# A gated delta-rule block on eight cores: GpSimd's short filter held back, statistics by halves of the tokens, sections of v turned on TensorE instead of through DRAM, and ScalarE's first product taken ahead of the long path

### What does this kernel compute?

```python
v = _short_conv(hidden_states @ Wv.T, vconv_w).reshape(B, L, H, -1)
delta, _S = _delta_rule(tr(q), tr(k), tr(v), jnp.swapaxes(beta, 1, 2))
short = _fir_conv(v, fir_short_w)
longp = _fir_conv(v, fir_long_w)
paths = (short, longp, delta, v)
gate_in = jnp.concatenate([hidden_states] + [stats(p) for p in paths], -1)   # mean and variance of each path
hmid = jax.nn.gelu(gate_in @ gate_w1.T + gate_b1, approximate=False)
logits = hmid @ gate_w2.T + base_bias.reshape(-1)
...
out = sum((probs[..., i, None] * p for i, p in enumerate(paths)))
out = out * jax.lax.rsqrt(jnp.mean(out * out, -1, keepdims=True) + 1e-05) * onorm_w
return out.reshape(B, L, -1) @ Wo.T

# in _delta_rule, for each chunk of 32 tokens: T is the inverse of a triangular matrix, then
u = T @ v
w = T @ kb
u_i = ui - wi @ S
o = qi @ S + attn @ u_i
S = S + jnp.swapaxes(ki, -1, -2) @ u_i
```

### Which lines change?

GpSimd's short filter now waits for a semaphore that VectorE raises with the last product of the inverse (line 1218). GpSimd's statistics run over half of the chunks at a time: V, long, short for the first eight chunks, then for the other eight; the four operations on `gsign` and `gabs`, that stood after the statistics of V, come after all six. VectorE waits for three of them ahead of the delta path's statistics of token tile 0, and for six ahead of tile 2. The sections of `v` are made by 16 transposes on TensorE from `vPast` (64 columns of zeros, then `vF`), ahead of the products of keys and queries, and copied by ScalarE in four copies of 96x512; the store, the load, the zeros in DRAM and the 12 filler matmuls ahead of the long filter are gone. ScalarE takes the first W and U before the long path. The toeplitz weights are laid out for the new place of the sections.

```diff
@@ -21,7 +21,7 @@
 TAPS = 4
 SHORT, LONG = 3, 63
 WIN = 96
-VROWS = C * (NC - 1) + WIN
+PAST = WIN - C
 NPATH = 4
 HID = 256
 FH, FD = 8, 16
@@ -194,7 +194,8 @@
         statscv, mvc3 = statsc[:].rearrange("p (t k) -> p t k", k=6), mvc[:].rearrange("p (t k) -> p t k", k=2)
 
         hT = sb("hT", T)
-        kF, qF, vF = sb("kF", T), sb("qF", T), sb("vF", T)
+        kF, qF, vPast = sb("kF", T), sb("qF", T), sb("vPast", PAST + T)
+        vF = vPast[:, PAST:]
         shF, mixF = sb("shF", T), sb("mixF", T)
         shTap = [shF, sb("sh1", T), sb("sh2", T)]
 
@@ -438,21 +439,10 @@
                         sp.dma_start(second[:, 0:D], a["second"][:, 0:D]).then_inc(s("q_inputs_loaded"), 16)
                     sp.dma_start(taps[:, n * k:n * k + n], bass.AP(a["taps"].tensor, n * k, [[0, P], [1, n]])).then_inc(s("v_inputs_loaded" if k else "q_inputs_loaded"), 16)
                 sp.dma_start(third[:], a["third"]).then_inc(s("third_loaded"), 16)
-                sp.dma_start(v_dram[0:LONG - 1, :], a["zeros"][0:LONG - 1, :]).then_inc(s("v_zeros_above"), 16)
-                sp.dma_start(v_dram[LONG - 1 + T:, :], a["zeros"][0:VROWS - (LONG - 1 + T), :]).then_inc(s("v_zeros_below"), 16)
                 sp.dma_start(toep[0:WIN, :], a["toep"]).then_inc(s("toep_loaded"), 16)
                 sp.dma_start(fourth[:], a["fourth"]).then_inc(s("fourth_loaded"), 16)
                 sp.dma_start(narrow[0:NROWS, :], a["narrow"]).then_inc(s("narrow_loaded"), 16)
 
-                sp.wait_ge(s("v_chunked"), 1)
-                for h in range(H):
-                    sp.dma_start(v_dram[LONG - 1:LONG - 1 + T, DH * h:DH * h + DH].rearrange("(c i) d -> i c d", i=C),
-                                 cm(p_val[V])[heads[h]]).then_inc(s("v_stored"), 16)
-                sp.wait_ge(s("v_stored"), 16 * H)
-                sp.wait_ge(s("v_zeros_above"), 16)
-                sp.wait_ge(s("v_zeros_below"), 16)
-                sp.dma_start(win[0:WIN, :].rearrange("p (c d) -> p c d", d=D),
-                             bass.AP(v_dram.tensor, 0, [[D, WIN], [C * D, NC], [1, D]])).then_inc(s("win_loaded"), 16)
 
                 for t in range(TURNED[0]):
                     for r in range(3):
@@ -536,21 +526,28 @@
                 pe.wait_ge(s("modF_ready"), 1)
                 pe.matmul(bank[0], crep[:], third[:, THIRD["wmod"]], start=True, stop=True).then_inc(s("mod_rows_made"), 1)
 
+                pe.wait_ge(s("v_past_filled"), 1)
+                pe.wait_ge(s("v_ready"), 1)
+                pe.wait_ge(s("beta_taken"), 1)
+                pe.wait_ge(s("A_ready"), 1)
+                for n, b in enumerate(WINDOW_BANKS):
+                    for c in range(4 * n, 4 * n + 4):
+                        m = pe.transpose(bank[b][0:WIN, D * (c % 4):D * (c % 4) + D], vPast[:, C * c:C * c + WIN], ident)
+                    m.then_inc(s("windows_turned"), 1)
+
                 pe.wait_ge(s("q_ready"), 1)
-                pe.wait_ge(s("A_ready"), 1)
                 for c in range(NC):
                     for h in range(H):
                         m = pe.matmul(bank[7][heads[h], C * c:C * c + C], chunk(kF, c)[heads[h]], chunk(qF, c)[heads[h]], start=True, stop=True)
                 m.then_inc(s("kq_made"), 1)
 
-                pe.wait_ge(s("q_ready"), 1)
+                pe.wait_ge(s("windows_taken"), 1)
                 for k in range(2):
                     w0 = THIRD["w1h"].start + P * k
                     pe.matmul(bank[2 + k], third[:, w0:w0 + P], hT[:], start=True, stop=True)
 
-                busy(WARM[2], 1)
                 pe.wait_ge(s("toep_loaded"), 16)
-                pe.wait_ge(s("win_loaded"), 16)
+                pe.wait_ge(s("windows_taken"), len(WINDOW_BANKS))
                 for j in range(DH):
                     for h in range(H):
                         ch = DH * h + j
@@ -880,6 +877,9 @@
                 act.wait_ge(s("k_summed"), 2)
                 steps.link(act.activation(nln[:, 0:NC], nsq[:, 0:NC], ACT.Ln, bias=eps_l2))
                 act.activation(nr[:, 0:NC], nln[:, 0:NC], ACT.Exp, scale=-0.5).then_inc(s("k_norms_ready"), 1)
+                for n, b in enumerate(WINDOW_BANKS):
+                    act.wait_ge(s("windows_turned"), n + 1)
+                    act.activation(win[0:WIN, 4 * D * n:4 * D * n + 4 * D], bank[b][0:WIN, :], ACT.Copy).then_inc(s("windows_taken"), 1)
 
                 act.wait_ge(s("third_loaded"), 16)
                 act.wait_ge(s("v_ready"), 1)
@@ -896,9 +896,6 @@
                 steps.link(act.activation(tv[:, 1:2], tv[:, 0:1], ACT.Exp, scale=-1.0))
                 act.activation(tv[:, 2:3], tv[:, 1:2], ACT.Ln, bias=one).then_inc(s("gate_exps"), 1)
                 act.activation(fl[:, 0:NPATH], third[:, THIRD["floor"]], ACT.Exp, scale=-1.0).then_inc(s("gate_exps"), 1)
-                act.wait_ge(s("long_made"), 1)
-                steps.link(act.activation(cm(p_val[LONG_]), bank[1].rearrange("p (j c) -> p c j", c=NC), ACT.Copy))
-                act.activation(p_sq[LONG_], p_val[LONG_], ACT.Square).then_inc(s("long_taken"), 1)
 
 
                 def take_wu(p):
@@ -974,6 +971,9 @@
                 stages = dict(gelu=gelu, gate_exp=gate_exp, square_mixed=square_mixed, mixed_rms=mixed_rms, second_rstd=second_rstd, third_rstd=third_rstd,
                               scale_normed=scale_normed, split0=split0, take_v=take_v, split1=split1, take_stack=of_last(take_stack), take_stack_early=of_early(take_stack))
                 take_wu(0)
+                act.wait_ge(s("long_made"), 1)
+                steps.link(act.activation(cm(p_val[LONG_]), bank[1].rearrange("p (j c) -> p c j", c=NC), ACT.Copy))
+                act.activation(p_sq[LONG_], p_val[LONG_], ACT.Square).then_inc(s("long_taken"), 1)
                 for step in range(STEPS):
                     if step == 2:
 
@@ -1035,6 +1035,7 @@
                     pool.memset(constants[:, P + n:P + n + 1], v)
                 pool.memset(constants[:, 0:P], 1.0).then_inc(s("constants_filled"), 1)
                 pool.memset(st[:], 0.0).then_inc(s("st_filled"), 1)
+                pool.memset(vPast[:, 0:PAST], 0.0).then_inc(s("v_past_filled"), 1)
                 pool.memset(ones[:], 1.0)
                 pool.memset(vaug4[:, :, :, FD:], 1.0).then_inc(s("vaug_filled"), 1)
                 for g in range(2):
@@ -1055,6 +1056,7 @@
                 pool.wait_ge(s("v_chunked"), 1)
                 pool.tensor_tensor(rr[:, :, 1, :], cm(p_val[V]), bc(br[:], 2, C), ALU.mult).then_inc(s("rhs_ready"), 1)
 
+                pool.wait_ge(s("low_left_multiplied"), 1)
                 for d in range(1, SHORT):
                     pool.wait_ge(s("short_tap"), d + 1)
                     i = pool.tensor_tensor(shF[:, d:], shF[:, d:], shTap[d][:, 0:T - d], ALU.add)
@@ -1062,28 +1064,31 @@
                         steps.link(i)
                 i.then_inc(s("short_ready"), 1)
 
-                def statistics(w, ready, before):
-
+                def statistics(w, half_of, ready, before):
+                    n, c_0 = NC // 2, NC // 2 * half_of
                     if before:
                         pool.wait_ge(s("path_stats"), before)
                     pool.wait_ge(s(ready), 1)
                     for k, m in enumerate((16, 8, 4, 2, 1)):
-                        dst = tree[k % 2][:, 0:2 * NC * m].rearrange("p (n d) -> p n d", d=m)
+                        dst = tree[k % 2][:, 0:2 * n * m].rearrange("p (n d) -> p n d", d=m)
                         if k == 0:
-                            for n, p in enumerate((cm(p_val[w]), cm(p_sq[w]))):
-                                i = pool.tensor_tensor(dst[:, NC * n:NC * n + NC], p[:, :, 0:m], p[:, :, m:2 * m], ALU.add)
+                            for x, p in enumerate((cm(p_val[w]), cm(p_sq[w]))):
+                                i = pool.tensor_tensor(dst[:, n * x:n * x + n], p[:, c_0:c_0 + n, 0:m], p[:, c_0:c_0 + n, m:2 * m], ALU.add)
                             steps.link(i)
                         else:
                             steps.link(pool.tensor_tensor(dst, src[:, :, 0:m], src[:, :, m:2 * m], ALU.add))
                         src = dst
-                    sums = tree[0][:, 0:2 * NC]
-                    stc = chunks(st)
+                    sums = tree[0][:, 0:2 * n]
+                    stc = chunks(st)[:, c_0:c_0 + n]
                     steps.link(pool.tensor_scalar(sums, sums, 1.0 / DH, None, ALU.mult))
-                    pool.tensor_scalar(stc[:, :, 2 * w], sums[:, 0:NC], 1.0, None, ALU.mult)
-                    steps.link(pool.tensor_tensor(tree[1][:, 0:NC], sums[:, 0:NC], sums[:, 0:NC], ALU.mult))
-                    pool.tensor_tensor(stc[:, :, 2 * w + 1], sums[:, NC:], tree[1][:, 0:NC], ALU.subtract).then_inc(s("path_stats"), 1)
-
-                statistics(V, "v_squared", 0)
+                    pool.tensor_scalar(stc[:, :, 2 * w], sums[:, 0:n], 1.0, None, ALU.mult)
```

(23 more changed lines are left out.)

### What did one profiled run look like?

One profiled execution on the slowest core, in us unless ns is written; L12 is line 12 of the kernel. 1 busy time (PEld: TensorE's weight loads), 2 busy tenths in 40 slices (PEclk: granted clock), 3 DMA queues, 4 the chain that ended last, 5 costly groups with the idle time before them and its releaser, 6 DMA issues.

```text
span 134.5 us, 4105 instructions; the slowest of 8 cores (131.4 to 134.5 us)
## 1 busy us (share of the span) xinstructions
PE 98.5 (73%) x1694; PEld 72.9 (54%) x1694; DVE 89.8 (67%) x308; ACT 56.8 (42%) x135; POOL 43.5 (32%) x78
## 2 busy tenths in 40 slices
PE   6979999994443687483395799654368879699993
PEld 6678664573443566362273486444246659435672
DVE  0550399999999764238948848785759795961641
ACT  3160311593000445161492376377341423289940
POOL 5044030006998989899910000000000920000000
PEclk9965899999655555555555555555555686999999
DMA  4899997137300000000000011161230000000011
GB/s 128 169 114 303 254 212 266 33 58 181 58 0 5 5 5 7 0 7 0 5 0 5 2 39 41 41 139 37 67 79 0 2 0 5 0 0 0 5 39 39
DMA packets 12132, 7.90 MB, mean 59 GB/s; under 512 B 8593, under 2 KB 11505, under 8 KB 11890
## 3 DMA queue, kind: packets, MB, share of 16 engines
q1 hardware_dynamic: 11824, 7.52, 24.4%
q10 hardware_dynamic: 290, 0.13, 0.3%
HBM read 6.34 MB, written 1.34 MB: 57 GB/s over the span
## 4 chain that ended last, share of the span: by engine, by line
PE 43%; DVE 30%; DMA 10%; issue 9%; ACT 5%; SPq 1%; ACTq 1%; DVEq 0%
PE psum L686 4%; PE psum L514 4%; DVE mx_tile L1370 4%; DMA shared<-v_padded 4%; DMA c_vector<-in_c 4%; PE psum L613 3%; PE psum L557 3%; PE psum L588 3%; PE psum L623 3%; DMA v_padded<-paths 2%; PE psum L760 2%; PE psum L791 2%; DVE prod L1298 2%; PE psum L710 2%; PE psum L784 2%
## 5 line engine op out<-in xcount | busy, mean ns | idle before, releaser
L1117 POOL TENSOR_TENSOR base<-h,fourth 128x512 f32<-128x512 f32 x1 | 1.3, 1262 | 36.5 <-DVE h L1337 36.5
L1370 DVE TENSOR_REDUCE mx_tile<-psum 128x2 f32<-128x512 f32 (+4 forms) x16 | 9.9, 647 | 1.6 <-PE psum L710 1.6
L477 PE MATMUL psum<-constants 128*128 128x128 f32 x62 | 9.7, 320 | 1.1 <-POOL constants L1036 1.1
L477 PEld LDWEIGHTS psum<-constants 128*128 128x128 f32 x62 | 9.2, 233 | 1.6 <-POOL constants L1036 1.1
L557 PE MATMUL psum<-shared 96*32 96x16 f32 x256 | 4.1, 215 | 7.9 <-issue 4.0
L710 PE MATMUL psum<-early 96*128 96x128 bf16 (+3 forms) x41 | 7.0, 295 | 3.6 <-DVE mx_tile L1370 2.1
L1018 ACT ACTIVATE shared<-psum 128x512 f32<-128x512 f32 (+1 forms) x16 | 8.2, 571 | 1.3 <-PE psum L760 1.2
L363 ACT ACT_TABLE_LOAD x6 | 7.7, 1283 | 2.3 <-issue 2.2
L597 PE MATMUL psum<-uC,kC 32*32 32x32 f32 x120 | 5.1, 245 | 4.4 <-DVE uC L1238 3.4
L557 PEld LDWEIGHTS psum<-shared 96*32 96x32 f32 x256 | 3.8, 155 | 8.3 <-issue 8.3
L588 PE MATMUL psum<-S,WU 32*32 32x32 f32 x120 | 5.0, 246 | 4.1 <-DVE S L1246 3.7
(11 more groups left out here) (251 smaller groups left out, 284.5 us busy)
## 6 DMA issues: line engine op xcount, KB each, us to landing
shared<-in_toep SPq DMA_DIRECT2D x1, 1536.0 KB, 13.9
fourth<-in_fourth SPq DMA_DIRECT2D x1, 1098.0 KB, 15.9
shared<-v_padded SPq DMA_DIRECT2D x1, 768.0 KB, 5.4
third<-in_third SPq DMA_DIRECT2D x1, 711.5 KB, 10.1
early<-qk_slots SPq DMA_DIRECT2D x3, 192.0 KB, 3.7
early<-in_taps SPq DMA_DIRECT2D x2, 256.0 KB, 6.4
qk_slots<-parts SPq DMA_DIRECT2D x4, 96.0 KB, 2.3
v_padded<-paths SPq DMA_DIRECT2D x4, 64.0 KB, 2.9
```

What stands on the lines that cost most here:

```text
L477: pe.matmul(bank[to][:, 3 * P:], constants[:, 0:P], constants[:, 0:P], start=True, stop=True)
L1370: dve.tensor_reduce(mx3[:, t - 1, ns[0]:ns[-1] + 1], bank[MAX_BANKS[i]][:, 0:keys * len(ns)].rearrange("p (m k) -> p m k", k=keys), AX, AL ...
```

### How fast was the old version?

| | |
|---|---|
| time, median of 3 runs (lowest to highest) | 136.97 us (134.86 to 137.03) |
| the profiled execution: its time, span of its slowest core | 136.3 us, 134.5 us |
| busy: TensorE, VectorE, ScalarE, GpSimd | 73%, 67%, 42%, 32% of the span |
| the chain that ended last, by engine | TensorE 43%, VectorE 30%, DMA 10%, issue 9%, ScalarE 5% |
| store of v to DRAM, load of the sections, on that chain | 26.91 to 30.12, 30.12 to 35.49 us |
| long filter on TensorE (line 557) | 35.63 to 43.69 us: 4.1 us busy, two pauses of 1.91 and 2.10 us with no release shown |
| ScalarE: long path taken, then the first W and U | 43.74 to 45.00 us, 44.90 to 45.16 us |
| TensorE's pause inside the scan, called issue | 53.49 to 55.05 us |
| granted TensorE clock, slices of 3.4 us from about 44 us to about 117 us | 0.5 to 0.6 of full speed |
| GpSimd's cast of line 1106; VectorE's addition of line 1276 in the same time | 57.97 to 61.56 us; 59.80 to 61.60 us |

### What was predicted before the run?

VectorE's inverse (43.84 us) and TensorE's long filter (43.69 us) end together ahead of the scan, which carries everything later. 137.0 - 2.5 + 1.0, and about 0.5 us for the scan's pause, gave 135.0 us, between 132.6 and 137.4.

### What happened to the run time?

Slower: a run takes 3.1% more time than it did.

The changed kernel takes 139.96 us (median of 4 runs, 138.78 to 141.09) where the kernel before takes 136.74 us (median of 4): a ratio of 1.031, with a 95% interval of 1.024 to 1.038. It is slower; 135.0 us were forecast, with 137.4 us as the upper bound. Medians are over all runs, while ratios and their intervals leave out a slower state that some runs fall into: two of these four (140.15 and 141.09 us), and all six of the kernel with the cast in eight pieces.

The account below looks back on a forecast made before the run.

Parts of the forecast that it names:

- The inverse: VectorE's last doubling, without GpSimd's short filter and statistics of v beside it, ends about 2.3 us sooner.
- The long filter: On TensorE, with sections no longer through DRAM (8.6 us), it starts near 31 to 33 us, done near 40 us.
- ScalarE's taking W and U first: Ahead of the scan, taking W and U before the long path saves another 0.3 us.
- When woG is ready: At the end of GpSimd's queue, started near 38 us: woG ready near 65 us instead of 56.2.
- when it is wanted: TensorE's first projection, which used woG at 67.9 us, would want it near 64 us; about 1 us lost.
- the 2.5 us at the start of the scan: The scan starts about 2.5 us sooner, from the earlier inverse and from W and U taken first.
- 0.5 us for the pause: In the scan: about 0.5 us in the sum for what its pause gives or keeps.
- The cast: GpSimd's cast of 3.6 us, which held an addition of VectorE for 1.6 us, only moves to a later place.
- 1.0 us for all that GpSimd gives back: The sum's only loss from GpSimd's later queue: about 1 us at the first projection, waiting for woG.
- The way to a slower time that the prediction named: woG at 68 us, cast and fillings holding two or three VectorE additions: about 139 us; slower by over 2%: chance 0.10.

### Why was the prediction wrong?

**The main cause.** The change sped up VectorE and TensorE ahead of the scan, but it made GpSimd's queue later and longer, and `woG`, the factor that the first projection reads, stands at its end. On the slowest core of the changed kernel GpSimd takes up the short filter at 37 us, when VectorE is done with the last product of the inverse, and works without a pause until `woG` is ready at 66 us. On the slowest cores `woG` comes 9.8 us later than before: 4.4 us because the short filter starts later (36.95 for 32.53 us), and 5.4 us because the queue from there to `woG` is longer (29.0 for 23.6 us): six half statistics took 21.9 us where three whole ones had taken 16.1 us. TensorE had the first mixed tile at 61 us and stood 4.5 us for `woG`. Right behind it, GpSimd's cast of 3.6 us held a scaling on VectorE for 3.4 us. On the median core a lead over the kernel before of 6.1 us at the first mixed tile became 1.6 us at the residual behind the projection and a lag of 1.8 us after the scaling. With the signs (the four operations on `gsign` and `gabs`) and `woG` moved between the two halves of the statistics the kernel took 136.3 us instead of 140.0, not to be told from the 136.6 us of the kernel before; with the cast cut into eight as well it took 135.6 us.

**The inverse: right.** The prediction said that without GpSimd beside it VectorE's last doubling would end about 2.3 us sooner. From the inverse's first large transpose to its end the median core took 23.3 us before and 21.1 us after, 2.3 us less. A run without GpSimd's wait ahead of the short filter, all else as changed, put 2 us back into the inverse and took 142.3 us.

**The long filter: right that it leaves, with the time too late.** It was expected to end near 40 us and ended at 34 us on the median core (35.3 us on the slowest); before, it ended at 42.4 us there, and on three cores later than the inverse. Together with ScalarE's taking W and U first this gave 1.6 us of lead between the inverse and the first U, where 0.3 us had been counted.

**When woG is ready: near, partly by luck; when it is wanted: a step that failed.** The prediction put `woG` near 65 us from the counts of GpSimd's work, and it came at 66.0 us on the slowest core. Two errors offset each other: GpSimd started at 36.95 us instead of 38, and a half statistic took 3.65 us instead of the estimated 3.3, 2.1 us more in all six. The prediction put TensorE's need near 64 us and so the loss at 1 us. TensorE was free for it at 61.6 us and lost 4.5 us. The lead at that place had been counted as about 4 us (67.9 to 64 us), of which the sum of the forecast held only the 2.5 us at the start of the scan and 0.5 us for the pause; on the median core it was 6.1 us, of which 2.3 us were the inverse, 1.6 us the earlier first U, 0.9 us an earlier start of the whole, and 1.3 us lay inside the scan, where TensorE's pause was shorter and an addition no longer stood behind the cast. Every further microsecond of lead only made the wait longer: the projection could not start before `woG`.

**The cast: the step that failed outright.** It was said that GpSimd's cast of 3.6 us, which had held an addition of VectorE for 1.6 us, only moves to a later place, at no new cost. It moved to a scaling that it held for 3.4 us, with the scan's next step behind it in VectorE's queue, and a memset and a multiplication on GpSimd held VectorE's normalisations of tiles 0 and 3 for 0.9 us each. The sum of the prediction had 1.0 us for all that GpSimd gives back; measured were 4.5 us of waiting and 1.8 us more under the cast, and 1.3 us later in the scan.

**The way to a slower time that the prediction named** was `woG` near 68 us with two or three additions of VectorE held by the cast and the fillings behind it, at 139 us. What came is close to it: `woG` at 66 us was enough, and the operations held were a scaling and two normalisations.

VectorE's operations were held by GpSimd in two ways in these traces. A scaling that reads two tiles (line 1334) waited out the cast (3.77 us, ending 0.15 us after it), and with the cast in eight pieces it took 0.78 us beside pieces of 0.61 us. A normalisation that reads one tile (line 1354) waited out the memset, which reads nothing (1.27 us, ending 0.08 us after it), while in the kernel before an addition of two tiles ran at its usual 0.42 us during that memset. By the trace the scaling starts 0.03 us ahead of the cast (67.76 and 67.79 us on the slowest core), and it is the scaling that was held. What decides whether an operation of VectorE is held was not shown.

**What stays open.** With the signs between the halves and the cast cut, 135.6 us is not clear of the 136.6 us before, though in its trace 5.6 us had been gained by the first mixed tile (medians of the cores); 1.5 us of that were left when the last normalisation ended. The trace shows VectorE's mixing slowed by 1.3 us on seven cores beside the pieces of the cast (1.85 us on the eighth), and the last tile's normalisation held by 0.85 us beside a multiplication on GpSimd; the rest is not accounted for. Nor was it tried what the later short filter costs with ScalarE's old order: without GpSimd's wait, GpSimd stood 4.8 us for the squares of the long path, which ScalarE now makes behind the first W and U. A kernel with the cast and the constants of the second attention out of the scan wasn't tried, so how much of the gain would then arrive is not shown.

### What carries over to other kernels?

When one engine's work is held back to free another, count the held engine's queue up to the first thing that anyone needs from it, and compare that with when the need comes after the gain, not before it. A producer at the end of a late queue turned each microsecond gained ahead of it into waiting here. Put what is needed first ahead of what is needed later, here the 5 us of signs and `woG` ahead of the statistics that tiles 2 and 3 use, which brought the kernel from 140.0 to 136.3 us. What GpSimd's cast of 3.6 us cost VectorE went by where it fell here: 1.6 us on an addition in the kernel before, 3.4 us on a scaling in the changed kernel, and about 0.4 us on that scaling with the cast in eight pieces. So look up what will stand under a long instruction in the new order, and cut it into pieces or move it.

### What did the runs show that was not expected?

On GpSimd half a statistic costs 3.6 us, and a whole one 4.65 us where VectorE is not in its last doubling: halving saves only 1.0 us each, as an operation on 128x128 takes 0.46 us and one on 128x256 takes 0.73 us, and the small ones (128x8 or 128x16) 0.2 to 0.3 us in both. Six halves took 21.9 us, where three whole ones would take 14 us at that price; in the kernel before they took 16.1 us, as the first ran beside the inverse and took 6.9 us.

In the view of waits, the first projection's wait of 4.5 us stood under "issue", with no engine named. What named it was the end of GpSimd's `woG`, 0.11 us before the start of the matmul that reads it.
